# The second arrangement of the projected queries filled by on-chip DMA instead of by ScalarE and VectorE

### What is the reference?

```python
q = jnp.einsum('dc,bcn->bdn', wq, x)                 # 32 x 1024
energy = jnp.einsum('bdn,bdm->bnm', q, q)            # x_q and x_k are one projection
attn = jax.nn.softmax(energy, axis=-1)
attn = attn / (EPS + attn.sum(axis=1, keepdims=True))
x_v = jnp.einsum('dc,bcn->bdn', adj, x) + bv[None, :, None]
x_r = jnp.einsum('bdn,bnm->bdm', x_v, attn)
t = jnp.einsum('dc,bcn->bdn', adj, x - x_r) + bt[None, :, None]
t = (t - bn_mean) * rsqrt(bn_var + BN_EPS) * gamma + beta
out = layernorm(x + (x + relu(t)), axis=-1)
```

### What was edited?

From map 1 on, the order of the parts is changed: `qa` now holds hi, lo, hi, and `qb` lo, hi, hi. ScalarE rounds `turn_ps` once, into `qa`, and VectorE subtracts once, in its middle third. Then SyncE issues two transfers within SBUF: partitions 32 to 95 of `qa` to partitions 0 to 63 of `qb` (256 KB), and partitions 0 to 31 of `qa` to partitions 64 to 95 of `qb` (128 KB). The first score block of a map waits for both, by a semaphore of its own; the values of the map wait for the split alone. Map 0 keeps its two casts and two splits, in the new order of parts. The transfers stand in SyncE's queue of waits between the load of a later map and the store of a finished one.

```diff
--- before.py
+++ after.py
@@ -135,6 +135,7 @@
         q_done = sem("q_done")
         q_rounded = sem("q_rounded")
         q_split = sem("q_split")
+        q_copied = [sem(f"q_copied{i}") for i in range(2)]
         scores_done = sem("scores_done")
         max_done = sem("max_done")
         exp_done = sem("exp_done")
@@ -196,6 +197,12 @@
 
         @block.sync
         def _(sp):
+            def copy_q(b):
+
+                sp.wait_ge(q_split, 4 * b + 4)
+                sp.dma_start(qb[0:2 * D, b % 2, :].bitcast(F32), qa[D:3 * D, b % 2, :].bitcast(F32)).then_inc(q_copied[b % 2], 16)
+                sp.dma_start(qb[2 * D:3 * D, b % 2, :].bitcast(F32), qa[0:D, b % 2, :].bitcast(F32)).then_inc(q_copied[b % 2], 16)
+
             sp.dma_start(x_sb[:, 0, HALVES[0]], x[0][:, HALVES[0]]).then_inc(first_half_loaded, 16)
             sp.dma_start(wq_sb[:, :], wq_rep).then_inc(wq_loaded, 16)
             sp.dma_start(x_sb[:, 0, HALVES[1]], x[0][:, HALVES[1]]).then_inc(x_loaded[0], 16)
@@ -203,11 +210,17 @@
             sp.dma_start(adj_sb[:, :], adj).then_inc(adj_loaded, 16)
             for b in range(1, XSLOTS):
                 sp.dma_start(x_sb[:, b, :], x[b]).then_inc(x_loaded[b], 16)
+            copy_q(1)
+            copy_q(2)
             for b in range(LAST):
                 if b + XSLOTS < B:
 
                     sp.wait_ge(resid_done, b + 1)
                     sp.dma_start(x_sb[:, b % XSLOTS, :], x[b + XSLOTS]).then_inc(x_loaded[b % XSLOTS], 16)
+                if b == 0:
+                    copy_q(3)
+                if b + 4 < B:
+                    copy_q(b + 4)
                 sp.wait_ge(norm_done, b + 1)
                 sp.dma_start(out[b], y_sb[:, b % 2, :]).then_inc(stored[b % 2], 16)
 
@@ -321,13 +334,17 @@
                     act.wait_ge(x_loaded[b % XSLOTS], 16 * (b // XSLOTS + 1))
                 act.copy(x_hi[:, b % 2, cols], x_sb[:, b % XSLOTS, cols]).then_inc(x_hi_done, inc)
 
+            def round_first_q():
+
+                for h, cols in enumerate(HALVES):
+                    act.wait_ge(q_done, h + 1)
+                    act.copy(qa[:, 0, cols], turn_ps[0:REP, cols]).then_inc(q_rounded, 1)
+                    act.copy(qb[:, 0, cols], turn_ps[0:REP, cols]).then_inc(q_rounded, 1)
+
             def round_q(b):
 
-                cuts, inc = parts_of(b)
-                for h, cols in enumerate(cuts):
-                    act.wait_ge(q_done, 2 * b + inc * (h + 1))
-                    act.copy(qa[:, b % 2, cols], turn_ps[0:REP, cols]).then_inc(q_rounded, inc)
-                    act.copy(qb[:, b % 2, cols], turn_ps[0:REP, cols]).then_inc(q_rounded, inc)
+                act.wait_ge(q_done, 2 * b + 2)
+                act.copy(qa[:, b % 2, :], turn_ps[0:REP, :]).then_inc(q_rounded, 4)
 
             def copy_vt(b, half):
                 if b >= 2:
@@ -369,7 +386,7 @@
             act.wait_ge(wq_loaded, 16)
             act.copy(wq_hi[:, :], wq_sb[:, :]).then_inc(wq_hi_done, 1)
             round_x(0, 1)
-            round_q(0)
+            round_first_q()
             act.wait_ge(const_mm, 1)
             act.copy(w_hi[:, C:2 * C], att_ps[:, 0, 0:C]).then_inc(w_hi_done, 1)
             round_x(1)
@@ -421,15 +438,19 @@
                 dve.tensor_tensor(x_lo[:, 0, cols], x_sb[:, 0, cols], x_hi[:, 0, cols].bitcast(F32),
                                   ALU.subtract).then_inc(first_x_lo_done, 1)
 
-            def split_q(b, part, half=0):
-
-                t, r = ((qa, 2 * D), (qb, D))[part]
-                cuts, inc = parts_of(b)
-                cols = cuts[half]
-
-                dve.wait_ge(q_rounded, 4 * b + 2 * inc * (half + 1))
-                dve.tensor_tensor(t[r:r + D, b % 2, cols], turn_ps[r:r + D, cols],
-                                  t[r:r + D, b % 2, cols].bitcast(F32), ALU.subtract).then_inc(q_split, inc)
+            def split_first_q(part, half):
+
+                t, r = ((qa, D), (qb, 0))[part]
+                cols = HALVES[half]
+                dve.wait_ge(q_rounded, 2 * half + 2)
+                dve.tensor_tensor(t[r:r + D, 0, cols], turn_ps[r:r + D, cols],
+                                  t[r:r + D, 0, cols].bitcast(F32), ALU.subtract).then_inc(q_split, 1)
+
+            def split_q(b):
+
+                dve.wait_ge(q_rounded, 4 * b + 4)
+                dve.tensor_tensor(qa[D:2 * D, b % 2, :], turn_ps[D:2 * D, :],
+                                  qa[D:2 * D, b % 2, :].bitcast(F32), ALU.subtract).then_inc(q_split, 4)
 
             def row_max(b, k):
                 dve.wait_ge(scores_done, NB * b + k + 1)
@@ -547,11 +568,11 @@
             dve.tensor_scalar(adj_scaled[:, :], adj_sb[:, :], bn_scale[:, 0:1], None, ALU.mult).then_inc(made_const, 1)
             dve.tensor_tensor(bn_part[:, :], bn_diff[:, :], bn_scale[:, :], ALU.mult).then_inc(bn_chain, 1)
 
-            split_q(0, 0, 0)
-            split_q(0, 1, 0)
-            split_q(0, 1, 1)
+            split_first_q(0, 0)
+            split_first_q(1, 0)
+            split_first_q(1, 1)
             adj_parts()
-            split_q(0, 0, 1)
+            split_first_q(0, 1)
             for t in range(START_SLOTS):
                 row_max(t // NB, t % NB)
                 if t == 0:
@@ -566,8 +587,7 @@
                 if t == 6:
                     first_recip(3)
                     first_recip(4)
-                    split_q(1, 0)
-                    split_q(1, 1)
+                    split_q(1)
                 if t == 8:
                     first_recip(5)
                 if t == 9:
@@ -580,8 +600,7 @@
                     combine(0, 1)
                     row_recip(1, 0)
                 if t == 14:
-                    split_q(2, 0)
-                    split_q(2, 1)
+                    split_q(2)
                 if t == 15:
                     row_recip(1, 1)
             for s in range(1, LAST):
@@ -600,10 +619,8 @@
                     if k == 4:
                         combine(s, 0)
                         if s + 2 < B:
-                            split_q(s + 2, 0)
+                            split_q(s + 2)
                     if k == 5:
-                        if s + 2 < B:
-                            split_q(s + 2, 1)
                         combine(s, 1)
                     if k == 6 and s >= 2:
                         normalise(s - 2, slice(0, N), norm_done)
@@ -669,8 +686,11 @@
                     pe.matmul(score_ps[:, 1, 0:P], zeros[:, :], zeros[:, :], start=True, stop=True)
 
             def scores(b, k):
-                if k == 0:
-                    pe.wait_ge(q_split, 4 * b + (3 if b == 0 else 4))
+                if k == 0 and b == 0:
+                    pe.wait_ge(q_split, 3)
+                elif k == 0:
+                    pe.wait_ge(q_split, 4 * b + 4)
+                    pe.wait_ge(q_copied[b % 2], 32 * ((b + 1) // 2))
                 if k == 4 and b == 0:
                     pe.wait_ge(q_split, 4)
                 if k >= 2 or b >= 1:
```

### Where does the old version spend its time?

One profiled execution on the slowest core, in us unless ns is written; L12 is line 12 of the kernel. 1 busy time (PEld: TensorE's weight loads), 2 busy tenths in 40 slices (PEclk: granted clock), 3 DMA queues, 4 the chain that ended last, 5 costly groups with the idle time before them and its releaser, 6 DMA issues.

```text
span 394.2 us, 8319 instructions; the slowest of 8 cores (391.2 to 394.2 us)
## 1 busy us (share of the span) xinstructions
PE 381.0 (97%) x2943; PEld 360.5 (91%) x2943; DVE 290.6 (74%) x554; ACT 247.1 (63%) x364; POOL 150.8 (38%) x126
## 2 busy tenths in 40 slices
PE   6899999999999999999999999999999999999992
PEld 5689899999999999999999999999999999999992
DVE  2676876859688695968869596886958688695845
ACT  4587776584858657484865748486575847656311
POOL 1244235170623517062361705336170532615141
PEclk9799999999999999999999999999999999999998
DMA  6100001002003030200303011030301103010112
GB/s 184 41 3 0 2 2 53 2 2 91 17 0 109 2 106 2 76 32 2 108 0 108 2 62 47 0 109 2 106 2 53 55 2 109 0 55 2 54 55 106
DMA packets 5367, 17.41 MB, mean 44 GB/s; under 512 B 848, under 2 KB 976, under 8 KB 5328
## 3 DMA queue, kind: packets, MB, share of 16 engines
q1 hardware_dynamic: 5184, 16.64, 12.2%
q10 hardware_dynamic: 144, 0.26, 0.2%
HBM read 8.51 MB, written 8.39 MB: 43 GB/s over the span
## 4 chain that ended last, share of the span: by engine, by line
PE 94%; DVE 2%; DMA 1%; issue 1%; ACT 1%; DVEq 0%; SPq 0%; POOLq 0%; ACTq 0%
PE att_ps L706 58%; PE score_ps L680 15%; PE turn_ps L695 4%; PE turn_ps L696 4%; PE turn_ps L697 4%; PE turn_ps L755 3%; PE turn_ps L649 2%; PE turn_ps L650 2%; PE turn_ps L648 2%; DMA x_sb<-x 1%; PE score_ps L669 1%; DVE neg_max L436 0%; DVE last_stats L529 0%; ACT probs L347 0%; DVE y_sb L514 0%
## 5 line engine op out<-in xcount | busy, mean ns | idle before, releaser
L706 PEld LDWEIGHTS att_ps<-values,probs 128*128 128x128 f32 x2048 | 245.5, 191 | 9.3
L706 PE MATMUL att_ps<-values,probs 128*128 128x129 f32 x2048 | 246.4, 275 | 0.0
L347 ACT ACTIVATE probs<-score_ps,neg_max 128x1024 f32<-128x1024 f32 x128 | 142.8, 1116 | 76.7 <-DVE neg_max L436 76.7
L436 DVE TENSOR_REDUCE neg_max<-score_ps 128x1 f32<-128x1024 f32 x128 | 154.9, 1220 | 23.6 <-PE score_ps L680 23.1
L680 PE MATMUL score_ps<-qb,qa 96*128 96x512 f32 x256 | 84.5, 420 | 0.9 <-ACT probs L347 0.4
L257 POOL TENSOR_TENSOR values<-vt,values 128x512 f32<-128x512 f32 (+1 forms) x30 | 25.0, 833 | 130.0 <-DVE values L465 130.0
L241 POOL TENSOR_TENSOR vt<-vt,value_bias 128x512 f32<-128x512 f32 x32 | 40.9, 1280 | 78.7 <-ACT vt L337 78.7
L680 PEld LDWEIGHTS score_ps<-qb,qa 96*128 96x128 f32 x256 | 40.4, 192 | 3.2 <-issue 1.6
L337 ACT COPY vt<-turn_ps 128x1024 f32<-128x1024 f32 x32 | 32.4, 1011 | 16.7 <-PE turn_ps L697 16.7
L490 DVE SCALAR_TENSOR_TENSOR pre<-att_ps,col_inv,vt 128x128 f32<-128x128 f32 x128 | 37.6, 346 | 6.3 <-DVE col_inv L484 2.8
L695 PE MATMUL turn_ps<-w_hi,x_hi 128*128 128x256 f32 x128 | 38.2, 298 | 1.7 <-DVE w_lo L449 1.5
(11 more groups left out here) (69 smaller groups left out, 258.1 us busy)
## 6 DMA issues: line engine op xcount, KB each, us to landing
x_sb<-x SPq DMA_DIRECT2D x15, 512.0 KB, 5.2
out<-y_sb SPq DMA_DIRECT2D x15, 512.0 KB, 2.9
x_sb<-x SPq DMA_DIRECT2D x2, 256.0 KB, 3.8
out<-y_sb SPq DMA_DIRECT2D x1, 256.0 KB, 2.1
out<-y_sb ACTq DMA_DIRECT2D x1, 256.0 KB, 2.3
adj_sb<-adj SPq DMA_DIRECT2D x1, 64.0 KB, 4.6
wq_sb<-wq_rep SPq DMA_DIRECT2D x1, 48.0 KB, 2.8
vec<-vectors SPq DMA_DIRECT2D x1, 3.0 KB, 4.7
```

The lines of the kernel that those rows point to most:

```text
L347: act.activation(probs[:, p, k, :], score_ps[:, k % 2, :], ACT.Exp, bias=neg_max[:, p, k:k + 1], accum_out=row_sum[:, p, k:k + 1]).then_in ...
L436: dve.tensor_reduce(neg_max[:, b % 2, k:k + 1], score_ps[:, k % 2, :], AX.X, ALU.max, negate=True).then_inc(max_done, 1)
L706: done = pe.matmul(att_ps[:, (b * NO + g) % 2, at:at + VW], probs[:, b % 2, i, j * P:(j + 1) * P], values[:, b % 2, i, :], start=(i == 0 a ...
```

### How long did it take before?

| what | before |
|---|---|
| time, median of 3 | 395.12 us (394.37 to 395.79) |
| profiled execution: span on the slowest core | 394.2 us |
| PE (TensorE matmul) busy | 381.0 us, 97% |
| DVE (VectorE) busy | 290.6 us, 74% |
| ACT (ScalarE) busy | 247.1 us, 63% |
| chain of waits that ended last | PE 94%, DVE 2%, DMA 1%, issue 1%, ACT 1% |
| casts of `turn_ps` into `qa` (ACT, L329) | 17, 957 ns each (1.01 us for all 1024 columns) |
| splits into `qa` (DVE, L431) | 17, 1159 ns each (1.22 us for all 1024 columns) |
| a 512 KB load into SBUF, issue to landing | 5.2 us |

### What was expected?

The prediction took TensorE to bound the kernel where the change acts, and added two start-phase stalls: 395.1 + 1.7 + 0.6, or 397.4 us. It forecast 397.2 us, with 394.8 to 400.0 as the range.

### Faster or slower?

Slower: a run takes 0.91% more time than it did.

The changed kernel takes 398.91 us (median), the kernel before 395.46 us beside it; the ratio is 1.0091, with a 95% interval of 1.0075 to 1.0107. That is 3.6 us slower (3.0 to 4.2 us).

What follows compares the result with a forecast made beforehand.

Steps and rivals of the forecast that it cites:

- TensorE bounds the steady stages: Steady stages, 60 to 200 us: TensorE is busy for all of 140 us at the full granted clock.
- the relief is worth nothing there: Steady stages: the cast and split each of 15 maps saves, 1.01 and 1.22 us, lie off the path, worth about nothing.
- The transfer is hidden in the steady stages: Steady stages: scores come 6.7 us after the split's end, the transfers take about 3.8 us, so these stages stay as they are.
- Two stalls in the start phase, 0.6 and 1.7 us: Start phase: TensorE stalls about 0.6 us at map 1 (3.2 us of room) and 1.7 us at map 2 (2.1 us).
- 3.8 us between the end of the split and the second landing: Each map's two transfers, 384 KB together, one issue behind the other: estimated 3.3 to 5 us, about 3.8 us.
- The way to the other side: Start phase: relieved VectorE and ScalarE let TensorE close small gaps, transfers landing in some 2 us: 393.8 us; over 0.3% faster: 0.08.
- the sum: Whole kernel: 395.1 us plus the start phase stalls of 1.7 and 0.6 us, or 397.4 us; 399.8 with transfers of 5 us.

### Why was the prediction right in direction and place, and too small?

**TensorE bounds the steady stages, and the relief is worth nothing there: right.** Before and after, TensorE is busy for all 140 us from 60 to 200 us at the full granted clock. From the transposes of the first map to the last-but-one transpose of the program it took 328.18 us before and 328.17 us after (on the other cores of both kernels 328.17 to 328.22 us). These are the lines, of before and then of after, both of core 7; the first line of after, map 2's first scores, is used further below:

```profile
58.08 1.04 PE L755 MATMUL turn_ps<-ident,pre 128*128 128x128 f32 x8
...
386.26 0.27 PE L765 MATMUL score_ps<-ident,pre 128*128 128x128 f32 x1
```
```profile
48.86 0.93 PE L700 MATMUL score_ps<-qb,qa 96*128 96x512 f32 x2 [1.88 <-DMA qb<-qa]
...
58.74 1.04 PE L775 MATMUL turn_ps<-ident,pre 128*128 128x128 f32 x8
...
386.91 0.27 PE L785 MATMUL score_ps<-ident,pre 128*128 128x128 f32 x1
```

From 60 to 386 us VectorE was busy for 12.9 us less and ScalarE for 12.0 us less (core 7 of both kernels), and that moved nothing there. With maps 1 and 2 filled by the engines and the other thirteen by transfer, the kernel took 0.9997 of the time of before (0.9982 to 1.0012).

**The transfer is hidden in the steady stages: right.** In the changed kernel a steady split ends at 207.4 us (core 3), the second transfer is issued at 208.0 us and takes 3.0 us, and the map's first scores come at 214.7 us:

```profile
206.15 1.22 DVE L452 TENSOR_TENSOR qa<-turn_ps,qa 32x1024 fp32r<-32x1024 f32 x1
...
207.98 0.57 SPq L204 DMA_DIRECT2D qb<-qa  x1
...
214.71 0.71 PE L700 MATMUL score_ps<-qb,qa 96*128 96x512 f32 x2
```

**Two stalls in the start phase, 0.6 and 1.7 us: right.** The prediction put 3.8 us between the end of the split and the second landing. Both transfers are issued by SyncE, for map 2 0.54 us apart, and land 3.1 us (the first) and 3.0 us (the second) after issue. So on core 3 the second, issued at 48.05 us, lands 3.6 us after the end of map 2's split at 47.44 us, and the scores start at 51.30 us. From the start of the split to the scores, map 1 went from 4.46 to 5.13 us (+0.67) and map 2 from 3.33 to 5.08 us (+1.75). The trace books waits of 0.71 and 1.88 us. From slot 6 to slot 16 (slots are the score blocks of the start phase, and slot 16 is map 2's first) it took 24.33 us before and 26.69 us after, 2.4 us more, where the sum had 2.3. The relief is contained in this: slots 6 to 7 and 14 to 15 became 0.35 us shorter each, since the exponential no longer stands behind a second cast (in slot 6 it begins 1.81 us after the start of the first cast before, 0.91 us after the start of the only one now). But the landing hangs on the split, and the split came hardly sooner (2.27 and 3.22 us behind the scores of its slot before, 2.12 and 3.25 us now), so the relief let TensorE reach its wait sooner and little else.

**The way to the other side, relief that closes gaps while the transfers land in some 2 us: not met.** The landings took 3.0 and 3.1 us. The relief alone, with no transfer and no wait for one, took 0.7 us out of the start phase, and the kernel then took 0.9975 of the time of before (0.9947 to 1.0003).

**The step that failed: the sum ended with the stalls.** It priced the stretch behind them at the full clock, without a term for the clock and without a reason for leaving it out. The granted clock fell to half, from 2.4 to 1.2 GHz, during or shortly behind the wait of 1.8 to 1.9 us, on seven of eight cores. On core 7 the way from map 2's first scores (48.86 us) to the transposes (58.74 us) takes 9.88 us; before it took 8.39 us (49.69 to 58.08 us), so the clock cost 1.5 us. The other six cores at half clock took 9.88 to 9.95 us; the core that kept its clock took 8.35 us. With eight products of zeros in the wait, so that the wait stayed as long and the clock stayed full, this way took 8.34 to 8.37 us on all eight cores, and the kernel took 397.42 us beside 395.16 us: 1.4 us of the loss were gone (0.6 to 2.2 us). The Trainium skill, TensorE: Matmul & The Clock Gate, section "What's actually happening", says that the throttled state is the default and that activity releases it. The run with products in the wait agrees as far as it goes: with them the clock stayed at 1.00. The Trainium skill, TensorE: Matmul & The Clock Gate, section "HAM oscillation — how this bites in real kernels", tells of the clock falling at a wait for a DMA, and counts half of the throttled time as lost. The traces agree: a mean clock of 0.79 over 8 us is 1.7 us of full-speed work not done, against 1.4 to 1.5 us measured.

**The sum as it should have stood:** 2.4 us for the stalls, net of relief, and 1.5 us for the clock, 3.9 us; measured were 3.6 us (3.0 to 4.2 us). The prediction summed 2.3 us and forecast 2.1 us (397.2 us); the missing term of 1.5 us is nearly the whole difference.

**The main cause, in one line:** in the start phase there are 2.1 us between the end of map 2's split and its scores, and the transfers take 3.6 us; the wait of 1.9 us and the half clock behind it (1.5 us) make nearly all of the 3.6 us lost. With map 2 alone filled by the engines the kernel took 1.0002 of the time of before (0.9992 to 1.0011), though the other fourteen maps were still filled by transfer. With only maps 1 and 2 filled by transfer, the loss was all there (1.0097, 1.0065 to 1.0128).

What stays open: why one core kept its clock through the same waits, and why only three of eight cores lost it where maps 3 to 15 went by the engines. No run separates that. Also, with map 2 alone filled by the engines, the wait for map 1 made the way from slot 6 to slot 16 0.5 to 0.6 us longer by the traces (24.8 to 25.0 us against 24.3 us), but the interval of the time allows at most 0.4 us.

### What carries over to other kernels?

Work taken from engines beside a TensorE that never idles brings nothing; what replaces it brings its latency along, and is to be compared with the room in each phase, not in the steady one alone. Here the filling of one map of fifteen by transfer, in the start phase, made nearly all of the loss. To a stall of TensorE of some 2 us, such as the one here, add the price of the clock behind it, read from matmul durations at both levels, before calling the sum complete.

### What did the runs show of the hardware?

- A transfer within SBUF took nearly the same time at 256 KB (3.1 us) as at 128 KB (3.0 us), and as a 512 KB store to DRAM (2.9 us). What came on top was the second issue in the queue, 0.54 to 0.59 us later. Whether the smaller transfer would land sooner alone is not shown, as it always ran behind the larger one.
- A wait of 0.6 to 0.7 us left the clock at full on all cores. One of 1.8 to 1.9 us took it to half on seven of eight cores (three of eight where maps 3 to 15 were filled by the engines): on core 7 at once, on cores 1, 4 and 6 only 1.3 to 1.5 us after work had resumed. Products of zeros in the wait held it at full on all eight.
- A 128 x 128 by 128 product of fp32 is recorded as two matmuls, some 0.11 us apart (32 of them in the 3.5 us ahead of the scores). Eight products are busy for 1.95 us and sixteen for 3.74 us.
